# Audio tower attention: the output projection behind the next step's first key expansion, and the fourth maxima product in front of the numerators

## Chip, cores and metric

The kernel runs on one core of a Trainium2 chip. The metric is the device time of one execution in microseconds (us), from start to end; lower is better. Before the change the median of three runs is 627.41 us.

## The reference, cut to what matters

An audio tower: tokens from 64 clips (125 frames of 192 numbers each), one attention layer with positive random features, one feed-forward mixing layer. The change touches the attention only. Its core, with B = 64, S = 125, 12 heads of 16, M = 64 features:

```
def softmax_kernel(data, proj, is_query):
    data_dash = einsum('bhsd,md->bhsm', data_normalizer * data, proj)
    diag = 0.5 * data_normalizer ** 2 * sum(data * data, axis=-1, keepdims=True)
    if is_query: stab = max(data_dash, axis=-1, keepdims=True)
    else:        stab = max(data_dash, axis=(-2, -1), keepdims=True)
    return ratio * (exp(data_dash - diag - stab) + EPS)
qp = softmax_kernel(q, proj, is_query=True)
kp = softmax_kernel(k, proj, is_query=False)
d_inv = 1.0 / einsum('bhsm,bhm->bhs', qp, sum(kp, axis=2))
ctx = einsum('bhsm,bhsd->bhmd', kp, v)
out = einsum('bhsm,bhmd,bhs->bhsd', qp, ctx, d_inv)
h = h + out.reshape(B, S, DIM) @ Wo
```

## The kernel before

The order of every engine is written out by hand, and semaphores tie the engines together. After a token stage (to about 81 us) comes a software pipeline over the 64 clips: step t works on clip t for the maxima, on clip t-6 and t-7 for the expansions, t-9 for the context, t-10 and t-11 in pairs for the numerators and quotients, and t-13 for the projection. Steps 0 to 15 are written out (the ramp), steps 16 to 63 are a loop of eight steps in the body, and steps 64 to 77 are written out and joined with the first steps of the feed-forward pipeline, whose steps are `mix0`, `mix1`, `mix2`; after them the feed-forward part runs by itself. In the loop many waits and addresses need a register instruction on the engine's sequencer, which order lists show as ISA or REGISTER_ALU. In the written-out steps they do not.

In a step TensorE issues, in this order: the first key expansion (L881, keys of clip t-7 into bank B_X[0]); maxima product 0 (`dash`, L873, into one of two banks B_M, each of which must have been read by the maximum before last); the z transposes (L903); the second key expansion; in even steps three transposes back of nT (L912), in one step of four also a transpose of mxk (L918) for the stabiliser; product 1; twelve context products (L933); the first query expansion (L888); the product L944, whose squares give diag, into bank B_RAW; two transposes of rn (L952); in one step of four L960; product 2; the second query expansion; in odd steps 12 numerator products for two clips (L975, 24 records); product 3. Then `att1`, the part with the projection: rnT times w_vo (L989, also into B_RAW), which waits for ScalarE's rnT and for its squares sq of this step.

ScalarE has, in order: in even steps csum (L1024) and nT (L1028), then the first exponential of the keys kf (L1005), the copy zT (L1037), the second kf, the queries (L1010), sq (L1046), the copy rnT (L1050), the second queries. VectorE has maximum 0 (L1062), in even steps the reciprocal rden (L1072) and, in one of four, stab (L1078), maximum 1, in even steps rn (L1084), the context sum csqz (L1093), in one of four off (L1100), maxima 2 and 3, the sum dg_all (L1107), and in `att1` the addition of the projection to h_all (L1114). GpSimd splits the keys into kh and kl (L1181, L1187), for the context products two steps later, and SyncE sends csqz to cbd by DMA for the numerators.

In the joined steps the orders of TensorE and VectorE are att0, mix0, att1, mix1 (and mix2), so the projection and its addition stand behind `mix0`. There VectorE's f_z (L1541) needs GpSimd's f_rstd (L1653), and TensorE's transposes L1310 need f_z.

## Time and profile before

| | us |
|---|---|
| median of three runs | 627.41 |
| lowest, highest | 627.02, 627.60 |
| the profiled execution | 627.44 |
| its span in the profile | 625.6 |

| stage | from, to (us) | length |
|---|---|---|
| tokens, then the attention's ramp | 0, 133.57 | 133.57 |
| attention loop, steps 16 to 60 | 133.57, 302.41 | 168.84 |
| its last steps | 302.41, 317.59 | 15.18 |
| joined steps, to about the first of the last additions | 317.59, 366.00 | 48.41 |
| feed-forward part | 366.00, 625.60 | 259.60 |

Over the span the matmuls are busy for 93%, VectorE for 81%, ScalarE for 78% and GpSimd for 52%. All times are us from the start of the span. A row of a timeline gives start, duration, engine, line and operation, the tile written and those read, how many instructions are merged in it, and in brackets the idle time of the engine in front of it with what ended it. Matmuls overlap their neighbours, so the distance of two starts, not the duration, is what a matmul takes from TensorE.

### The profile page before, as it was taken

To read this page: it belongs to the slowest core of one execution; us is meant where nothing else is said; L and a number is where in the kernel's file an instruction comes from. 1 tells how busy PE (TensorE), PEld (TensorE's weight loads), DVE (VectorE), ACT (ScalarE), POOL (GpSimd) and SP (SyncE) were. 2 spreads that over 40 slices of the span, in tenths; PEclk is the share of its full clock that TensorE was granted. 3 is DMA by queue.
4 is the path that set the end of the run, shared out by engine and by line. 5 is a ranking of instruction groups with operands and counts; after the bars stand their busy time and mean duration, and the time that the engine had idled before them with its cause. 6 is when DMAs were issued, how large, how long until landed. Compare 5 with 4: busy or idle time off the path is not lost.

```text
span 625.6 us, 18614 instructions
## 1 busy us (share of the span) xinstructions
PE 582.9 (93%) x5421; PEld 472.9 (76%) x5421; DVE 509.8 (81%) x1618; ACT 485.5 (78%) x1485; POOL 325.6 (52%) x561
## 2 busy tenths in 40 slices
PE   5898689999999999999999989999999999999986
PEld 2564335677777777777777779998899989999974
DVE  1689878899999999999977788888888888888663
ACT  3889735988888888888897677887777787778763
POOL 2336774987777777777778233333333333333220
PEclk9999855999999999999999999999999999999999
DMA  4430000111111111111111000000000000000011
GB/s 122 123 81 14 5 2 1 18 15 16 14 13 13 13 13 13 13 13 13 14 15 16 8 0 23 25 27 26 25 21 24 25 27 25 25 21 24 26 32 38
DMA packets 71229, 15.23 MB, mean 24 GB/s; under 512 B 61535, under 2 KB 70884, under 8 KB 71176
## 3 DMA queue, kind: packets, MB, share of 16 engines
q1 hardware_dynamic: 70618, 14.49, 11.2%
q8 instruction: 21, 0.34, 0.2%
q14 instruction: 32, 0.26, 0.1%
q10 hardware_dynamic: 558, 0.14, 0.1%
HBM read 5.21 MB, written 6.14 MB: 18 GB/s over the span
## 4 chain that ended last, share of the span: by engine, by line
PE 69%; DVE 7%; ACT 7%; issue 4%; DMA 0%; ACTq 0%; SPq 0%; DVEq 0%
PE bank L1382 8%; PE bank L989 8%; PE bank L873 6%; PE bank L1327 6%; PE bank L1355 6%; PE bank L975 4%; PE bank L1368 3%; PE bank L881 3%; PE bank L1398 3%; PE bank L1399 3%; PE bank L1342 3%; PE bank L888 3%; PE bank L933 3%; PE bank L1310 2%; PE bank L912 2%
## 5 line engine op out<-in xcount | busy, mean ns | idle before, releaser
L1187 POOL TENSOR_TENSOR kl<-kf,kh 125x768 f16<-125x768 f32 x64 | 105.2, 1643 | 9.4 <-POOL kh L1181 0.3
L1005 ACT ACTIVATE kf<-bank,ln 125x384 f32<-125x384 f32 x128 | 75.3, 590 | 22.6 <-PE bank L881 22.3
L1062 DVE TENSOR_REDUCE mxk<-bank 125x6 f32<-125x384 f32 x128 | 67.5, 550 | 20.0 <-PE bank L873 19.8
L1447 ACT ACTIVATE f_prob<-bank,f_nmax 125x125 f32<-125x125 f32 x192 | 67.5, 363 | 7.4 <-DVE f_nmax L1525 6.8
L1181 POOL CAST kh<-kf 125x768 f16<-125x768 f32 x64 | 52.7, 824 | 37.5 <-ACT kf L1005 23.3
L1653 POOL TENSOR_TENSOR f_rstd<-f_vare,neg_half 125x1 f32<-125x1 f32 x64 | 36.9, 577 | 64.5 <-DVE f_vare L1529 64.0
L1062 DVE TENSOR_REDUCE mx_all<-bank 125x384 f32 (+1 forms) x128 | 67.3, 547 | 0.8 <-issue 0.2
L989 PE MATMUL bank<-w_vo,rnT 84*125 84x192 f32 x256 | 55.3, 339 | 10.0 <-ACT rnT L1050 8.5
L989 PEld LDWEIGHTS bank<-w_vo,rnT 84*125 84x125 f32 x256 | 40.5, 187 | 17.8 <-ACT sq L1046 13.2
L873 PE MATMUL bank<-w_q,ysT_all 84*125 84x384 bf16 x128 | 45.8, 364 | 2.2 <-DVE mxk L1062 1.1
L1493 DVE TENSOR_TENSOR h_all<-bank,h_all 125x192 f32 (+1 forms) x64 | 22.7, 355 | 30.2 <-PE bank L1399 29.8
L873 PE MATMUL bank<-w_ke,ysT_all 84*125 84x384 bf16 x128 | 46.6, 374 | 0.0
L888 PE MATMUL bank<-zT,w_qe 120*128 120x125 bf16 x384 | 43.0, 221 | 0.6 <-ACT kf L1005 0.5
L881 PE MATMUL bank<-w_ke,zT 120*125 120x384 bf16 x128 | 42.7, 337 | 0.0
L1436 ACT ACTIVATE f_mixT<-bank 128x375 f32<-128x375 f32 x32 | 15.5, 485 | 32.6 <-PE bank L1345 32.6
L1010 ACT ACTIVATE qf_odd<-bank,ln 128x375 f32<-128x375 f32 x64 | 36.8, 574 | 5.0 <-PE bank L888 3.7
L1355 PE MATMUL bank<-f_wh,f_zTh 128*125 128x224 f32 x128 | 40.6, 317 | 0.0
L1382 PE MATMUL bank<-f_zTh,f_wh 128*128 128x504 f32 x96 | 40.2, 419 | 0.0
L1413 ACT ACTIVATE f_zTh<-bank 128x250 fp32r<-128x250 f32 x64 | 24.4, 381 | 19.2 <-PE bank L1310 18.4
L1046 ACT ACTIVATE sq<-bank 125x384 f32<-125x384 f32 x64 | 31.6, 494 | 9.8 <-PE bank L944 9.8
L1447 ACT ACTIVATION_READ_ACCUMULATOR f_prob<-bank,f_nmax 125x1 f32 x192 | 39.1, 203 | 0.0
L1382 PE MATMUL bank<-f_zTh,f_wl 128*128 128x504 f32 x96 | 38.8, 405 | 0.0
(243 smaller groups left out, 2127.0 us busy)
## 6 DMA issues: line engine op xcount, KB each, us to landing
out<-h_all SPq DMA_DIRECT2D x64, 93.8 KB
xg<-in_x SPq DMA_DIRECT2D x16, 195.3 KB
cbd<-csqz SPq DMA_DIRECT2D x128, 24.0 KB, 1.9
f_w<-in_f_w SPq DMA_DIRECT2D x1, 304.0 KB
f_w<-in_f_w SPq DMA_DIRECT2D x2, 152.0 KB
wqk_a<-in_wq SPq DMA_DIRECT2D x1, 144.0 KB
wqk_a<-in_wk SPq DMA_DIRECT2D x1, 144.0 KB
wv_a<-in_wv SPq DMA_DIRECT2D x1, 144.0 KB
```

The lines of the kernel that those rows point to most:

```text
L873: nc.tensor.matmul(dash_bank(t, c)[0:S, 0:HALF], ysT_all[:, t, :], w[0:KY, (c % 2) * HALF:(c % 2 + 1) * HALF], start=True, stop=True).then ...
L881: nc.tensor.matmul(B_X[half][0:S, 0:HALF], zT[u % 2][:, 1, :], w_ke[:, half * HALF:(half + 1) * HALF], start=True, stop=True).then_inc(p[" ...
L888: last = nc.tensor.matmul(B_X[half][:, n * S:(n + 1) * S], w_qe[:, f:f + 128], zT[u % 2][:, 0, :], start=True, stop=True)
L989: last = nc.tensor.matmul(B_RAW[0:S, 0:DIM], rnT[(j - PJ) % 2][:, n, :], w_vo[:, n, :], start=(n == 0), stop=(n == 1))
L1005: nc.scalar.activation(kf[u % 2][:, half * HALF:(half + 1) * HALF], B_X[half][0:S, 0:HALF], ACT.Exp, bias=ln4[0:S, :]).then_inc(a["ek"], 1)
L1062: nc.vector.reduce_max(mx_all[:, t, c * HH:(c + 1) * HH] if c < 2 else mxk[:, j, (c - 2) * HH:(c - 1) * HH], dash_bank(t, c)[0:S, 0:HALF]. ...
L1181: nc.gpsimd.tensor_copy(kh[(j - KQ) % 2][0:S, :], kf[(j - KQ) % 2][:, :]).then_inc(g["kh"], 1)
L1187: nc.gpsimd.tensor_tensor(kl[(j - KQ) % 2][0:S, :], kf[(j - KQ) % 2][:, :], kh[(j - KQ) % 2][0:S, :], ALU.subtract).then_inc(g["kl"], 1)
L1327: last = nc.tensor.matmul(B_S[0:S, e * S:(e + 1) * S], ql[:, s, :], kr[:, s, :], start=False, stop=(e == NE - 1), skip_group_check=True)
L1355: nc.tensor.matmul(B_V[0:S, 0:DIM + NH], zpart(x, u, s)[:, 0:S], w[:, r, 2 * DIM:FW], start=(k == 0), stop=(k == len(PASSES) - 1), skip_gr ...
L1382: last = nc.tensor.matmul(B_TILE[(n + u) % 2][:, 0:G * SP], w[:, r, n * 128:(n + 1) * 128], zpart(x, u).rearrange("p b s -> p (b s)"), sta ...
L1447: last = nc.scalar.activation(prob[u][:, e, 0:S], B_S[0:S, e * S:(e + 1) * S], ACT.Exp, bias=nmax[u][:, e:e + 1], accum_out=prob[u][:, e, ...
```

## The change

`att1` is gone from TensorE and VectorE. The projection of clip b is issued one step later, in step b+14 instead of b+13 (`ATT_SKEW` 14; the transposes of rn and the copy rnT keep step b+13 as `RT`). On TensorE it stands behind the first key expansion and product 0, in front of the z transposes. On VectorE its addition stands behind maximum 0. Product L944 of a step now waits for that step's addition instead of the last one's, as both use B_RAW, and the projection waits for the squares of the step before. Besides, product 3 stands in front of the numerators. In the joined steps the projection stands in front of `mix0` of its step. There is one more joined step with a projection (77).

```
 def both(b, t):                       # TensorE; VectorE alike
     att0(b, b % 8, b // 8)
     mix0(t, t % 16, t // 16)
-    att1(b, b % 8, b // 8)
     mix1(t, t % 16, t // 16)
     mix2(t, t % 16, t // 16)
...
-    Z, KQ, CT, NU, BK, PJ = 6, 7, 9, 10, 11, ATT_SKEW
+    Z, KQ, CT, NU, BK, RT, PJ = 6, 7, 9, 10, 11, 13, ATT_SKEW
...
                 expand_k(t - KQ, j - KQ, 0)
             if there(t, BATCH):
                 dash(t, 0)
+            b = t - PJ
+            if there(b, BATCH):
+                pe.wait_ge(a["rnT"], b + 1)
+                pe.wait_ge(a["sq"], t if there(t - 1, BATCH) else BATCH)
+                if due(b) and not there(t - 1, BATCH):
+                    pe.wait_ge(d["h"], b)
+                for n in range(2):
+                    last = nc.tensor.matmul(B_RAW[0:S, 0:DIM], rnT[(j - PJ) % 2][:, n, :], w_vo[:, n, :],
+                                            start=(n == 0), stop=(n == 1))
+                last.then_inc(p["proj"], 1)
...
-                if due(t - PJ):
-                    pe.wait_ge(d["h"], t - PJ)
+                if due(t - PJ + 1):
+                    pe.wait_ge(d["h"], t - PJ + 1)
...
                 expand_q(t - KQ, j - KQ, 1)
+            if there(t, BATCH):
+                dash(t, 3)
             b = t - NU
...
                 last.then_inc(p["num"], 1)
-            if there(t, BATCH):
-                dash(t, 3)
```

In the attention loop, TensorE at the end of an odd step and the start of an even one, before:

```order
L888 MATMUL bank<-zT,w_qe 128x125 x2
L970 ISA
L975 MATMUL bank<-qf_even,cbd 32x126 [waits d_rn,cbd_in1,cbd_in0]
L975 MATMUL bank<-qf_even,cbd 32x126 x5
L975 MATMUL bank<-qf_odd,cbd 32x126 x6
L872 REGISTER_ALU
L873 MATMUL bank<-w_ke,ysT_all 125x384 [waits d_max]
L984 REGISTER_ALU
L985 REGISTER_ALU [waits a_rnT]
L989 MATMUL bank<-w_vo,rnT 125x192 [waits a_sq]
L989 MATMUL bank<-w_vo,rnT 125x192
L880 ISA
```

The same place in the changed kernel, where lines 863, 871, 878 and 895 are the old 873, 881, 888 and 989, and 977 the old 975:

```order
L862 REGISTER_ALU
L863 MATMUL bank<-w_ke,ysT_all 125x384 [waits d_max]
L972 ISA
L977 MATMUL bank<-qf_even,cbd 32x126 [waits d_rn,cbd_in1,cbd_in0]
L977 MATMUL bank<-qf_even,cbd 32x126 x5
L977 MATMUL bank<-qf_odd,cbd 32x126 x6
L870 ISA
L871 MATMUL bank<-w_ke,zT 125x384 [waits a_eq]
L862 ISA
L863 ISA [waits d_max]
L863 MATMUL bank<-w_q,ysT_all 125x384
L890 REGISTER_ALU
```

Product 3 has moved in front of the numerators, and the next step's expansion and product 0 in front of the projection, which follows behind the last row. In an even step the rows are these without the numerators. Product 0's wait for a maximum (d_max) is on a register instruction.

On VectorE, from the end of an odd step to the reciprocal of an even one, before:

```order
L1107 ISA [waits a_sq]
L1107 TENSOR_REDUCE dg_all<-sq 125x24
L1113 REGISTER_ALU
L1114 ISA [waits p_proj]
L1114 TENSOR_TENSOR h_all<-bank,h_all 125x192
L1061 ISA
L1062 ISA [waits p_dash]
L1062 TENSOR_REDUCE mx_all<-bank 125x6
L1071 REGISTER_ALU
L1072 RECIPROCAL rden<-bank 125x24 [waits p_back]
```

And after:

```order
L1101 ISA [waits a_sq]
L1101 TENSOR_REDUCE dg_all<-sq 125x24
L1050 ISA
L1051 ISA [waits p_dash]
L1051 TENSOR_REDUCE mx_all<-bank 125x6
L1060 REGISTER_ALU
L1061 ISA [waits p_proj]
L1061 TENSOR_TENSOR h_all<-bank,h_all 125x192
L1065 REGISTER_ALU
L1066 RECIPROCAL rden<-bank 125x24 [waits p_back]
```

The addition has moved from in front of maximum 0 to behind it.

## Rows read from the trace of the kernel before

**Rows 1.** Busy time of each engine in the loop, steps 16 to 60.

```profile
core 0: us, PE busy (x) PEld busy (x) DVE busy (x) ACT busy (x) POOL busy (x), PEclk, DMA share, GB/s
133.57:302.41 168.84, 161.95 (x2071) 134.27 (x2069) 152.39 (x376) 147.42 (x396) 124.94 (x143) 1.00 0.12 13
```

**Rows 2.** Waits in 133.5 to 310: total us, times, longest.

```profile
ACT kf L1005 <- PE bank L881: 17.9, 23, 0.8
DVE mxk L1062 <- PE bank L873: 15.9, 23, 0.8
PEld bank L989 <- ACT sq L1046: 12.5, 23, 0.7
```

**Rows 3.** Timeline, TensorE, steps 44 to 46 of the loop.

```profile
239.59 0.28 PE L903 MATMUL bank<-identb,zt_all 125*120 125x125 bf16 x2
...
243.64 0.28 PE L903 MATMUL bank<-identb,zt_all 125*120 125x125 bf16 x2
...
244.55 0.33 PE L944 MATMUL bank<-w_raw,ysT_all 84*125 84x384 bf16 x1
...
245.72 0.49 PE L975 MATMUL bank<-qf_odd,cbd 128*32 128x126 f32 x10
246.14 0.38 PE L873 MATMUL bank<-w_ke,ysT_all 84*125 84x384 bf16 x1
246.35 0.81 PE L989 MATMUL bank<-w_vo,rnT 84*125 84x192 f32 x4
247.00 0.33 PE L881 MATMUL bank<-w_ke,zT 120*125 120x384 bf16 x1
...
247.33 0.27 PE L903 MATMUL bank<-identb,zt_all 125*120 125x125 bf16 x2
...
250.18 0.91 PE L989 MATMUL bank<-w_vo,rnT 84*125 84x192 f32 x4 [0.50 <-ACT rnT L1050]
```

**Rows 4.** Timeline, VectorE, the same steps.

```profile
242.38 1.01 DVE L1062 TENSOR_REDUCE mxk<-bank 125x6 f32<-125x384 f32 x2
...
246.55 0.56 DVE L1062 TENSOR_REDUCE mxk<-bank 125x6 f32<-125x384 f32 x1 [0.70 <-PE bank L873]
...
249.71 1.01 DVE L1062 TENSOR_REDUCE mxk<-bank 125x6 f32<-125x384 f32 x2
```

**Rows 5.** Timeline, ScalarE, the same steps.

```profile
246.42 0.19 ACT L1024 ACTIVATE csum<-bank 128x3 f32<-128x3 f32 x1
...
249.68 0.37 ACT L1050 ACTIVATE rnT<-bank 84x250 f32<-84x250 f32 x1
```

**Rows 6.** Timeline, VectorE, a step of the ramp and a single maximum.

```profile
94.42 1.01 DVE L1062 TENSOR_REDUCE mxk<-bank 125x6 f32<-125x384 f32 x2
...
247.75 0.55 DVE L1062 TENSOR_REDUCE mx_all<-bank 125x384 f32 x1
```

**Rows 7.** Timeline, TensorE, the same step of the ramp.

```profile
95.02 1.04 PE L873 MATMUL bank<-w_q,ysT_all 84*125 84x384 bf16 x2 [0.45 <-DVE mxk L1062]
```

**Rows 8.** Timeline of the first joined step, TensorE, then ScalarE.

```profile
318.68 0.92 PE L989 MATMUL bank<-w_vo,rnT 84*125 84x192 f32 x4 [0.20 <-ACT rnT L1050]
...
318.52 0.56 ACT L1010 ACTIVATE qf_odd<-bank,ln 128x375 f32<-128x375 f32 x1
...
320.33 0.37 ACT L1037 ACTIVATE zT<-bank 120x250 bf16<-120x250 f32 x1
```

**Rows 9.** Timeline of joined steps, GpSimd, then VectorE.

```profile
327.10 1.64 POOL L1187 TENSOR_TENSOR kl<-kf,kh 125x768 f16<-125x768 f32 x1
328.70 0.56 POOL L1653 TENSOR_TENSOR f_rstd<-f_vare,neg_half 125x1 f32<-125x1 f32 x1
...
327.46 1.39 DVE L1541 TENSOR_SCALAR f_z<-h_all,f_mv,f_rstd 125x192 f32<-125x192 f32 x1
...
360.64 0.41 DVE L1541 TENSOR_SCALAR f_z<-h_all,f_mv,f_rstd 125x192 f32<-125x192 f32 x1
```

**Rows 10.** Waits in 317.5 to 366.

```profile
PEld bank L989 <- ACT rnT L1050: 3.6, 7, 1.1
```

**Rows 11.** Timeline of steps 75 and 76, TensorE, then VectorE.

```profile
358.74 0.92 PE L989 MATMUL bank<-w_vo,rnT 84*125 84x192 f32 x4 [0.82 <-ACT rnT L1050]
...
363.53 0.36 DVE L1114 TENSOR_TENSOR h_all<-bank,h_all 125x192 f32<-125x192 f32 x1 [1.28 <-PE bank L989]
```

More of the change, by code:

```diff
@@ L224, in both @@
                     mix0(t, t % 16, t // 16)
-                    att1(b, b % 8, b // 8)
                     mix1(t, t % 16, t // 16)
                     mix2(t, t % 16, t // 16)
-                joined(pe, att_step, mix_step, both)
+                joined(pe, att0, mix_step, both)
             @block.scalar
@@ L254, in _ @@
             def _(dve):
[L255 removed]
+                att0 = att["vector"](dve)
                 mix0, mix1 = mix["vector"](dve)
[L258 to L260 removed]
                 def mix_step(t, j, i):
@@ L268, in both @@
                     mix0(t, t % 16, t // 16)
-                    att1(b, b % 8, b // 8)
                     mix1(t, t % 16, t // 16)
-                joined(dve, att_step, mix_step, both)
+                joined(dve, att0, mix_step, both)
             @block.gpsimd
@@ L977, in step @@
                 last.then_inc(p["num"], 1)
-            if there(t, BATCH):
-                dash(t, 3)
-        def step1(t, k, i):
-            j, i = k % 4, 2 * i + k // 4
-            b = t - PJ
-            if there(b, BATCH):
-                pe.wait_ge(a["rnT"], b + 1)
-                pe.wait_ge(a["sq"], t + 1 if there(t, BATCH) else BATCH)
-                if due(b) and isinstance(b, int):
-                    pe.wait_ge(d["h"], b)
-                for n in range(2):
-                    last = nc.tensor.matmul(B_RAW[0:S, 0:DIM], rnT[(j - PJ) % 2][:, n, :], w_vo[:, n, :],
-                                            start=(n == 0), stop=(n == 1))
-                last.then_inc(p["proj"], 1)
-        return step, step1
+        return step
     def scalar(act):
@@ L1068, in step @@
                 maxima(t, j, i, 0)
+            b = t - PJ
+            if there(b, BATCH):
+                dve.wait_ge(p["proj"], b + 1)
+                nc.vector.tensor_tensor(h_all[:, b, 0:DIM], B_RAW[0:S, 0:DIM], h_all[:, b, 0:DIM], ALU.add)\
+                    .then_inc(d["h"], 1)
             b = t - BK
@@ L1108, in step @@
                     .then_inc(d["dg"], 1)
-        def step1(t, k, i):
-            j, i = k % 4, 2 * i + k // 4
-            b = t - PJ
-            if there(b, BATCH):
-                dve.wait_ge(p["proj"], b + 1)
-                nc.vector.tensor_tensor(h_all[:, b, 0:DIM], B_RAW[0:S, 0:DIM], h_all[:, b, 0:DIM], ALU.add)\
-                    .then_inc(d["h"], 1)
-        return step, step1
+        return step
     def gpsimd(pool):
```

25 lines of the change are left out of this document (9 added, 16 removed).

## Prediction

> **What bounds the kernel now.** I read the busy time by stage first: the attention loop (from product L944 of step 16 to that of step 60, 44 steps, a pattern of four) is nearly full on three engines at once, 162 us of matmuls, 152 of VectorE and 147 of ScalarE in 168.84 us [rows 1]. No share names the bound there, so I went to the waits of that stretch, and then to the timeline of one group of four steps. The waits [rows 2] show a ring: TensorE's projection L989 waits for ScalarE's work, 12.5 us on its weight loads, ScalarE's first key exponential waits for the expansion L881 that stands behind the projection, and VectorE waits 0.7 us for the fourth maxima product L873, 15.9 us in 23 waits. The timeline gives the places. I number the four maxima products and maxima of a step 0 to 3. Steps with odd t carry the numerators L975, even ones the transposes back L912. In an odd step product 3 stands behind 24 numerator records, and VectorE sits idle 0.70 us in front of its maximum at 246.55 [rows 4]. In an even step TensorE stands idle for 0.50 us until 250.18, since the projection waits for rnT, which ends at 249.68 + 0.37 = 250.05 [rows 3, 5]. A group of four steps lasts 168.84 x 4 / 44 = 15.35 us [rows 1].
>
> **What the order does in the loop.** Removed: nothing but a wait. Every engine issues the same matmuls and vector instructions. At the end of an odd step TensorE now has product 3, numerators, key expansion L881, product 0 of the next step, projection; before: numerators, product 3, projection, key expansion, product 0. The sum of these pieces is the same, so from one z transpose (L903) in an odd step to that of the even step I keep 247.33 - 243.64 = 3.69 us [rows 3]. Registers and waits are issued by the same sequencer in order, so behind a wait that holds, all that stands after it is late: projection, z transposes, second expansion, product 1 and the context products.
>
> In the even step the old stall goes: the key expansion leaves right behind product 3, and ScalarE gets its first exponential before its queue is empty, so its 23 waits for L881, 17.9 us [rows 2], become nothing there. But what is late next is product 0 of the odd step. It writes the bank that product 2 of the even step filled, and must wait for that maximum on VectorE. Before, the projection stood in front of product 0 and hid this wait. So the chain of two steps runs: maximum 2 of the even step (0.55 us [rows 6]; two in a row take 1.01, so one starts 0.46 behind the other [rows 4]), then the signal to TensorE, product 0, projection, z transposes, 3.69 us to the next even z transposes, and from there through transposes back, reciprocal, maximum 1, rn, context sum to maximum 2 again. That last piece is the same code in the same order except that the addition h_all stands earlier, where VectorE is free anyway; I read it as 249.71 - 247.33 = 2.38 us and, in the one step of four that also carries the stabiliser, 242.38 - 239.59 = 2.79 us [rows 3, 4].
>
> The prices of the head of the chain: the signal is seen in the ramp, where a maximum ending at 94.42 + 0.55 = 94.97 lets a waiting product start at 95.02, 0.05 us [rows 6, 7]. In the loop the wait of product 0 sits on a register instruction ahead of the product, as the wait on rnT did, and that one took 250.18 - 250.05 = 0.13 us [rows 3, 5]. I take 0.13, the row of the same form, and keep 0.05 as the low end. The product behind a stall takes 246.35 - 246.14 = 0.21 us, the projection 247.00 - 246.35 = 0.65 [rows 3]. So head = 0.55 + 0.13 + 0.21 + 0.65 = 1.54. Two pairs: 2 x (1.54 + 3.69) + 2.38 + 2.79 = 15.63 us for four steps, against 15.35: **0.28 slower**. With 12 groups in steps 16 to 63 that is **+3.4 us**. With the 0.05 us signal it is 15.47 and +1.5. At the other end stand the transposes back, which wait for nT, and nT for csum and the numerators. Their last record ended at 245.72 + 0.49 = 246.21, csum started at 246.42 when ScalarE came free [rows 3, 5]: 0.21 of slack. They now end 0.15 nearer to the z transposes, since product 3 is no longer between. That leaves about nothing for the signal; 0.04 us lost there in each pair would make +4.4.
>
> On the weight load of a product behind a stall the trace and a page can be set side by side. At 246.14 the product takes 0.21 us, where the one at 247.00 takes 247.33 - 247.00 = 0.33 for two in a row, 0.17 each [rows 3]. The Trainium skill (TensorE: Matmul & The Clock Gate, section "Step-by-step: what each phase is for") says that the engine pulls weight loads ahead of running matmuls within its queue. By that alone product 0 would cost 0.17, and the loop 1 us less; the row speaks against it where the queue had run dry.
>
> The moved addition on VectorE costs nothing: behind maximum 0 it waits for the projection, but the next item, the reciprocal, waits for the transposes back in any case, and those stand behind the projection. Product L944, which now waits for this step's addition, is reached 244.55 - 243.64 = 0.91 us behind the z transposes [rows 3]. In an odd step the addition stands behind four reductions, 4 x 0.46 behind the start of maximum 2, lasts 0.36 [rows 11], and so ends 2.2 behind that start, 0.66 behind the z transposes at 1.54. That is 0.25 us of cover; were it gone, each 0.1 us would cost 2.4 us over 24 odd steps. SP, GpSimd and the DMAs of cbd issue the same; the numerators move back by one product, 0.17 us.
>
> **The joined steps** (64 to 77, attention draining beside the feed-forward part) issue without loop registers, and no maxima products are left, so nothing replaces the stall. (a) Steps 64 to 69: the projection at 318.68 holds back the next key expansion, and ScalarE, through with its queries at 318.52 + 0.56, copies z only at 320.33 [rows 8]. With the expansion first, ScalarE goes on at once, and z follows a projection of 0.75 and its own 0.3: 319.8. That is 0.5 us at each of three even steps, 1.6 at most. But GpSimd works back to back there, and VectorE's f_z took 1.39 us at 327.46 because it ended only as GpSimd's kl did, 327.10 + 1.64 [rows 9]; at 360.64 it took 0.41. Kl does not move, so part is given back: I take -1.0, between 0 and -1.6. The SBUF rule of the Trainium skill (SBUF — State Buffer, section "Who interferes with whom") says that one of the two engines gets the shared port pair for a whole instruction and the other blocks. By that an earlier f_z inside kl gains nothing, and only one that starts in front of kl gains; the trace agrees. (b) The waits of the projection for rnT in 317.5 to 366 are 3.6 us in 7 [rows 10]; less 1.5 for three of them under (a) and 1.1 for the longest under (c), about 1.0 is left: -0.8. (c) Steps 75 and 76: TensorE stood 0.82 us in front of the projection at 358.74, and VectorE 1.28 us in front of the addition at 363.53 with the feed-forward work queued behind it [rows 11]. Both waits go; what is late next is z on ScalarE and f_z on VectorE, so of 2.1 us I take -1.4. (d) The last addition now stands in step 77: +0.4 (0.36 [rows 11]). Sum: -1.0 - 0.8 - 1.4 + 0.4 = **-2.8 us**, between -0.8 and -4.3. From 366 us on the code is the same, so the shift arrives whole. In the ramp (steps 0 to 15) the projection stands in front of the same z transposes as before; I take 0.
>
> **Sum.** +3.4 - 2.8 = +0.6 on the profiled execution's 627.44 us (span 625.6 and 1.8 around it), which is 0.03 above the median of the three runs: **628.0 us**.
>
> **Rivals.** *VectorE's ring costs more than the joined steps give back* (slower). Place: product 0 of the odd steps waiting for maximum 2. The sum is +4.4 in the loop and only -0.8 in the joined steps, if GpSimd pins VectorE there, 631.0. It decides from a group of 15.70 us with joined gains under 2.8. For it: no slack at nT, little at L944. Against it: both come out just positive. *The loop stays level and the joined steps give* (faster): the signal costs 0.05, +1.5, and the joined steps give 3.8: 625.1. For it: the ramp's row [rows 6, 7]. Against: the register in the loop. *The stalls simply vanish* (faster): 12.5 us of waits in 44 steps [rows 2] are 13.6 in 48; with 2.8 of the joined steps that gives 611.0. Against it stands that VectorE's ring needs 15.63 by the rows. *The change does not do what it says*: with product 3 in front of the numerators VectorE has maximum 3 earlier by 0.7 us, but the reciprocal of the next step waits for the transposes back all the same, so its idle time only moves. Then the swap alone gives 627.4, no change, and the sum above is all the projection's; that is the case I expect, so it has no chance of its own.
>
> **How the numbers follow.** A measurement of this kernel tells 0.2%, 1.25 us, from no change. Forecast (within 626.2 to 628.7): 0.42. Slower ring, 628.7 to 631: 0.35. Level loop, 625 to 626.2, and joined steps at their best, to 623.5: 0.19. Vanished stalls: 0.04. So faster 0.23, same 0.42, slower 0.35. The bounds of the two terms give 627.44 + 1.5 - 4.3 = 624.6 and 627.44 + 4.4 - 0.8 = 631.0; the ends together are rare, and the range that holds 8 in 10 is 625.3 to 630.5.
>
> **What would show it.** In the new profile, per group of four in the loop: 15.6 us from L944 to L944; product 0 of odd steps starting 0.13 us behind the end of the even step's third maximum after some 0.6 us of standing, 24 times; VectorE's 0.70 us in front of maximum 3 gone and waits in front of the maximum 0, the addition and the reciprocal of even steps instead; ScalarE waiting for the z transposes in odd steps, no longer for L881. In the joined steps no wait of the projection for rnT. Wrong if the group is under 15.4 (then the ring is shorter than I read), or if the joined steps end less than 1 us nearer to the loop's end.

## The result, and the profile after

| | kernel before | kernel after |
|---|---|---|
| median of the runs | 627.28 us (627.02 to 627.60, 4 runs) | 635.21 us (633.86 to 636.98, 4 runs) |
| ratio, 95% interval | 1 | 1.0107 (1.0076 to 1.0139) |
| profiled execution | 627.44 us, span 625.6 | 633.86 us, span 632.0 |
| start and ramp, to product L944 of step 16 | 133.57 | 134.57 |
| loop, L944 of step 16 to L944 of step 63 | 179.99 | 184.82 |
| mean group of four steps (steps 24 to 56) | 15.35 | 15.76 |
| L944 of step 63 to the 15th layer-norm statistics | 56.77 | 57.65 |
| from there to the end | 255.2 | 255.0 |

The change makes the kernel 7.9 us slower at the median, 1.1%. The forecast was 628.0, with 630.5 as the upper end. The span grew by 6.4 us: 4.8 in the loop, 0.9 in the joined steps, and 1.0 ahead of step 0, where the code is the same, less 0.2 behind the joined steps. A layer-norm statistic is one BATCH_NORM_STATS2 of VectorE in the feed-forward part; the n-th of them is a mark in time for the joined steps. Of the lines of the kernel after that are not named so far, L1087 is the context sum (L1093 before), L912 the transposes back and L1297 the transposes of f_z (L1310 before).

Busy time of each engine from step 16 to step 60 (columns as in [rows 1]), to be held against [rows 1]:

```profile
134.57:307.96 173.39, 161.97 (x2071) 131.95 (x2069) 159.80 (x376) 151.01 (x396) 124.72 (x143) 1.00 0.11 13
```

TensorE does the same 162 us of work, now in 173.39 us instead of 168.84. VectorE's busy time grows by 7.4 us with the same 376 instructions, so its share says nothing on its work. The waits of that stretch (total us, times, longest):

```profile
PEld bank L863 <- issue: 17.9, 22, 0.8
...
ACT zT L1026 <- PE bank L903: 17.6, 22, 1.0
...
PE bank L863 <- DVE mxk L1051: 11.4, 22, 0.6
DVE mx_all L1051 <- PE bank L863: 4.6, 22, 0.2
DVE rden L1066 <- PE bank L912: 4.4, 22, 0.2
```

Against [rows 2] the projection's wait for ScalarE, ScalarE's wait for the key expansion and VectorE's 0.7 us in front of maximum 3 are gone. In their place product 0 waits for VectorE's maximum 2, 22 times, and ScalarE waits for the z transposes behind it. Two heads of that chain on TensorE, 16 us apart:

```profile
214.73 0.33 PE L871 MATMUL bank<-w_ke,zT 120*125 120x384 bf16 x1
215.52 0.37 PE L863 MATMUL bank<-w_q,ysT_all 84*125 84x384 bf16 x1 [0.46 <-DVE mxk L1051]
215.73 0.81 PE L895 MATMUL bank<-w_vo,rnT 84*125 84x192 f32 x4
216.38 0.28 PE L903 MATMUL bank<-identb,zt_all 125*120 125x125 bf16 x2
...
231.17 0.37 PE L863 MATMUL bank<-w_q,ysT_all 84*125 84x384 bf16 x1 [0.50 <-DVE mxk L1051]
231.39 0.89 PE L895 MATMUL bank<-w_vo,rnT 84*125 84x192 f32 x4
232.12 0.28 PE L903 MATMUL bank<-identb,zt_all 125*120 125x125 bf16 x2
```

and on VectorE:

```profile
214.83 1.01 DVE L1051 TENSOR_REDUCE mxk<-bank 125x6 f32<-125x384 f32 x2
...
230.48 1.01 DVE L1051 TENSOR_REDUCE mxk<-bank 125x6 f32<-125x384 f32 x2
```

From maximum 2 to the z transposes the first head takes 216.38 - 214.83 = 1.55 us, which is the forecast's 1.54. The second takes 232.12 - 230.48 = 1.64. Groups take 15.62 and 15.88 us in turn. Product 0 of the first head starts 215.52 - 214.83 - 0.55 = 0.14 us behind the end of maximum 2.

In the joined steps, TensorE in front of the numerators of token pair 29 (step 69), and behind them:

```profile
340.09 0.34 PE L878 MATMUL bank<-zT,w_qe 120*128 120x125 bf16 x3
342.47 0.52 PE L977 MATMUL bank<-qf_even,cbd 128*32 128x126 f32 x10 [2.04 <-issue]
...
343.80 1.49 PE L895 MATMUL bank<-w_vo,rnT 84*125 84x192 f32 x4
345.08 0.53 PE L871 MATMUL bank<-w_ke,zT 120*125 120x384 bf16 x1
```

The projection takes 1.49 us where it took 0.81 to 0.89. The windows around it show why (last but two: the granted clock):

```profile
339.40:340.40 1.00, 1.00 (x20) 0.61 (x16) 0.85 (x5) 1.00 (x4) 1.00 (x1) 1.00 0.07 17
340.40:342.40 2.00, 0.03 (x1) 0.00 (x0) 1.64 (x7) 0.81 (x3) 1.85 (x4) 1.00 0.22 24
...
343.40:346.80 3.40, 3.40 (x26) 3.25 (x26) 1.61 (x6) 2.34 (x7) 0.91 (x2) 0.52 0.06 7
```

TensorE stood for 2 us, and soon after its clock was at 0.52 on the mean of a window of 3.4 us: 1.2 GHz instead of 2.4, but for the window's edge. "issue" as the releaser means that no engine held it. The numerators wait for cbd, which SyncE's DMAs fetch after VectorE's context sum:

```profile
338.67 0.43 DVE L1087 TENSOR_REDUCE csqz<-bank 128x90 f32<-128x270 f32 x1
```

That ends at 339.10, and the numerators start 3.37 us later. The DMA queues of 339.6 to 343.2 (busy tenths in 40 slices, then packets, MB and share by queue):

```profile
DMA  0000007016860000489200000000000000178500
...
q1 hardware_dynamic: 1200, 0.07, 18.7%
q8 instruction: 1, 0.02, 1.8%
```

One packet of code, 16 KB, starts in the seventh slice, at 340.15, and lasts 1.04 us; cbd's packets run in the slices from 340.32 to 340.68 and 341.04 to 341.4, the last few until 341.6. (Those at 342.7 to 343.1 belong to the next clip.)

### The profile page after: what moved, and what is told of

It is laid out like the page before. It is cut to its first block, busy times and chain, and to the rows that moved or that the text cites. A ratio compares the mean times of both kernels' runs of the same rounds, so it can differ in the third digit from the quotient of the medians.

```text
span 632.0 us, 18620 instructions
## 1 busy us (share of the span) xinstructions
PE 582.5 (92%) x5421; PEld 471.2 (75%) x5421; DVE 517.9 (82%) x1618; ACT 488.8 (77%) x1485; POOL 325.0 (51%) x561
## 4 chain that ended last, share of the span: by engine, by line
PE 69%; DVE 10%; ACT 4%; issue 3%; POOL 1%; POOLq 0%; DVEq 0%; ACTq 0%
PE bank L1369 8%; PE bank L863 7%; PE bank L1314 6%; PE bank L895 6%; PE bank L1342 6%; PE bank L977 4%; PE bank L1355 3%; PE bank L1385 3%; PE bank L871 3%; PE bank L1386 3%; DVE mxk L1051 3%; PE bank L1329 3%; PE bank L878 2%; PE bank L933 2%; PE bank L1297 2%
## 5 line engine op out<-in xcount | busy, mean ns | idle before, releaser
L1051 DVE TENSOR_REDUCE mx_all<-bank 125x384 f32 (+1 forms) x128 | 69.9, 552 | 8.0 <-PE bank L863 5.9
L1051 DVE TENSOR_REDUCE mxk<-bank 125x6 f32<-125x384 f32 x128 | 65.3, 551 | 1.6 <-PE bank L863 1.3
L895 PE MATMUL bank<-w_vo,rnT 84*125 84x192 f32 x256 | 53.7, 332 | 0.0
L871 PE MATMUL bank<-w_ke,zT 120*125 120x384 bf16 x128 | 44.7, 349 | 0.2
L895 PEld LDWEIGHTS bank<-w_vo,rnT 84*125 84x125 f32 x256 | 42.4, 189 | 2.5
L1026 ACT ACTIVATE zT<-bank 120x250 bf16<-120x250 f32 x64 | 24.7, 387 | 22.6 <-PE bank L903 22.5
L863 PEld LDWEIGHTS bank<-w_q,ysT_all 84*125 (+1 forms) x128 | 18.3, 144 | 28.4 <-issue 19.9
```

Source lines behind the costliest of these rows:

```text
L863: nc.tensor.matmul(dash_bank(t, c)[0:S, 0:HALF], ysT_all[:, t, :], w[0:KY, (c % 2) * HALF:(c % 2 + 1) * HALF], start=True, stop=True).then ...
L871: nc.tensor.matmul(B_X[half][0:S, 0:HALF], zT[u % 2][:, 1, :], w_ke[:, half * HALF:(half + 1) * HALF], start=True, stop=True).then_inc(p[" ...
L895: last = nc.tensor.matmul(B_RAW[0:S, 0:DIM], rnT[(j - PJ) % 2][:, n, :], w_vo[:, n, :], start=(n == 0), stop=(n == 1))
L1051: nc.vector.reduce_max(mx_all[:, t, c * HH:(c + 1) * HH] if c < 2 else mxk[:, j, (c - 2) * HH:(c - 1) * HH], dash_bank(t, c)[0:S, 0:HALF]. ...
```

## Experiments

Each run but after_again is one edited kernel. In what follows L is the loop as in the table above, J the stretch from step 63 to the 15th statistics, "landing" the time from the end of the context sum to the numerators of pair 29, "standing" TensorE's idle time in front of these. Some of the expectations call their place step 71 or "steps 71 and 73"; pair 29 belongs to step 69, pair 30 to step 71. All times are those of the profiled executions, but for medians and ratios. Where TensorE comes to the numerators late, as in joined_add_late, "landing" is its doing and not the DMA's.

| kernel | median | ratio to before | group | L | J | landing | standing | clock 0.50 in J |
|---|---|---|---|---|---|---|---|---|
| before | 627.28 | 1 | 15.35 | 179.99 | 56.77 | 3.01 | 0.28 | no |
| after | 635.21 | 1.0107 (1.0076 to 1.0139) | 15.76 | 184.82 | 57.65 | 3.37 | 2.04 | 3.4 us |
| after_again | 634.67 | 1.0130 (1.0097 to 1.0163) | 15.76 | 185.07 | 57.71 | 3.32 | 2.00 | 3.4 us |
| swap_alone | 627.93 | 1.0007 (0.9990 to 1.0024) | 15.34 | 180.40 | 56.50 | 2.70 | under 0.25 | no |
| move_alone | 629.57 | 1.0034 (1.0014 to 1.0054) | 15.62 | 183.44 | 55.90 | 2.70 | 1.37 | no |
| old_joined | 631.48 | 1.0066 (1.0042 to 1.0091) | 15.76 | 184.94 | 56.45 | 2.71 | under 0.25 | no |
| joined_alone | 627.21 | 0.9995 (0.9980 to 1.0010) | 15.35 | 179.99 | 56.19 | 2.70 | 1.38 | no |
| waits_early | 632.26 | 1.0064 (1.0045 to 1.0082) | 15.66 | 185.76 | 56.08 | 2.70 | 1.37 | no |
| rn_late | 632.83 | 1.0075 (1.0050 to 1.0100) | 15.85 | 185.97 | 56.03 | 2.70 | 1.38 | no |
| half_even | 630.26 | 1.0035 (1.0011 to 1.0058) | 15.36 | 180.21 | 58.17 | 3.80 | 2.47 | 3.4 us |
| half_odd | 636.51 | 1.0134 (1.0081 to 1.0187) | 15.76 | 184.86 | 56.67 | 3.35 | 2.02 | no |
| hold_clock | 635.51 | 1.0136 (1.0113 to 1.0160) | 15.76 | 184.95 | 59.46 | 3.90 | 2.57 | 3.4 us |
| hold_69 | 633.39 | 1.0078 (1.0056 to 1.0099) | 15.76 | 184.99 | 56.70 | 3.32 | 0.83 | no |
| pad | 639.01 | 1.0154 (1.0115 to 1.0194) | 15.75 | 185.31 | 58.77 | 3.52 | 2.19 | 6.8 us |
| add_late | 633.65 | 1.0083 (1.0056 to 1.0110) | 15.76 | 184.92 | 58.12 | 4.35 | 1.66 | no |
| joined_add_late | 626.76 | 0.9983 (0.9962 to 1.0005) | 15.35 | 180.00 | 56.66 | 3.21 | under 0.25 | 3.4 us |
| combined | 631.52 | 1.0072 (1.0041 to 1.0102) | 15.57 | 184.91 | 55.88 | 2.70 | 1.37 | no |

### Which part costs: swap_alone, move_alone, old_joined, joined_alone

swap_alone is the kernel before with

```diff
                 expand_q(t - KQ, j - KQ, 1)
+            if there(t, BATCH):
+                dash(t, 3)
             b = t - NU
...
                 last.then_inc(p["num"], 1)
-            if there(t, BATCH):
-                dash(t, 3)
```

> The kernel before with one edit: product 3 in front of the numerators; the projection stays at the end of the step. Theory A (VectorE's ring: product 0 of the odd step waits for the even step's maximum 2, and only the projection's move bares that wait): VectorE's 0.7 us in front of maximum 3 move to the next reciprocal, the loop group stays at 15.35 us (+-0.05), total 627.3 (+-0.7). Theory B (the numerators, one product of 0.17 us later, run nT, csum and the transposes back late): the group grows by up to 2 x 0.17 = 0.34 us, 12 groups, 631.

move_alone is the kernel after with these four lines the other way round.

> The kernel after with product 3 put back behind the numerators; the projection stays in its new place. Theory A: the chain from maximum 2 over product 0 and the projection is the same as in the kernel after, group 15.76, total 635 (+-1.5). Theory B: the slowdown belongs to the swap, group 15.35 to 15.45, total 629 or less.

The windows of eight groups, steps 24 to 56 (columns as above), first of swap_alone, then of move_alone, then of the kernel after:

```profile
165.59:288.31 122.72, 117.75 (x1508) 97.37 (x1506) 112.06 (x274) 107.24 (x288) 90.74 (x104) 1.00 0.11 13
```
```profile
164.97:289.90 124.93, 116.63 (x1507) 96.39 (x1505) 112.07 (x274) 108.22 (x288) 90.72 (x104) 1.00 0.11 13
```
```profile
166.04:292.08 126.04, 117.75 (x1508) 95.94 (x1505) 116.16 (x274) 109.82 (x288) 90.69 (x104) 1.00 0.11 13
```

The swap alone costs nothing: theory A as expected, B falls. The move alone costs (124.93 - 122.79) / 8 = 0.27 us a group (122.79 is the kernel before's window of the same steps). The two together cost 0.41, so that the swap, harmless by itself, costs another 0.14 once the projection has moved; neither theory had that. It lies in the odd steps, 4.08 and 4.20 us instead of 4.02 and 4.14. There the numerators, one product later, leave nT later: its last part ends 0.09 us ahead of the transposes back with the swap, 0.22 without, and the three transposes take 0.39 us to the next product instead of 0.33. This is the slack at nT that the forecast's high end spoke of. That it makes the 0.14 is read from these rows; no run changes nT alone.

In old_joined the joined steps keep their old order behind the new loop; joined_alone is the reverse:

```diff
                 def both(b, t):
                     att0(b, b % 8, b // 8)
                     mix0(t, t % 16, t // 16)
-                    att1(b, b % 8, b // 8)
...
+            if isinstance(t, int) and BATCH < t < BATCH + PJ + 1:
+                step1(t - 1, k - 1, i)
```

(`att1` is called `step1` inside the attention's code), with the last two lines behind product 0 on TensorE and behind maximum 0 on VectorE.

> The kernel after, but in the joined steps (65 to 77) the projection and its addition stand where they stood before, behind the first part of the feed-forward step. Theory J (in the joined steps the addition in front of the reciprocal and the context sum sends cbd's DMA late, TensorE stands 2.4 us and its granted clock falls): no wait over 1 us in front of the numerators of the joined steps, granted clock 1.00 throughout them, loop still 4.9 us longer, total 631.5 to 632.5. Rival K (the fall of the clock is a matter of the loop's longer group or of chance, and the joined order is as good as before): total within 1 us of the kernel after, 635, clock falls here too.

> The kernel before up to step 64; in the joined steps (65 to 77) the projection and the addition stand where the kernel after has them. The loop is the old one, group 15.35. By the profiles of the kernels with the new joined order the stretch from step 63 to the 15th layer-norm statistics takes 0.9 us less than the old order when the clock stays and 0.9 more when it falls. Theory: 626.4 (+-0.5) without the fall, 628.3 with it. Rival (the prediction's term, -2.8, was right and the loop's phase spoiled it): 624.5.

old_joined keeps the loop's 184.94 us and has J of 56.45, and its clock stays at 1.00, which is what theory J expected and rival K not. But the new joined order by itself does not bring the clock down: move_alone has it and keeps 1.00. Of the loss at the median, 4.3 us stay with the old joined order. joined_alone has J of 56.19, against 56.50 of swap_alone with the old order. It cannot be told from the kernel before, where 626.4 was expected. The new joined order, left undisturbed, gives 56.0 us (mean of move_alone, rn_late, waits_early, joined_alone and combined) against 56.5 (swap_alone and old_joined): -0.5, not -2.8.

### Is it the ring: rn_late, half_even, half_odd, combined

rn_late puts rn, in the steps with maxima, behind maximum 2:

```diff
                 maxima(t, j, i, 2)
+                normalise(t, j, i)
                 maxima(t, j, i, 3)
```

> The kernel after, but VectorE's rn of the even steps (0.42 us from its start to the next item's) stands behind maximum 2 instead of in front of it. Same work, same results. Theory A: maximum 2, and with it product 0, projection and z transposes, come 0.42 us earlier in each of 24 pairs; the group goes from 15.76 to 14.92 us, or to the 14.8 us at which TensorE is full; up to -10 us, less what becomes late next; I expect 626 to 630. Theory B (the numerators' side, nT and the transposes back, sets the group): the wait in front of product 0 shrinks, another takes its place, total 634 to 636.

Waits of its eight groups:

```profile
DVE off L1098 <- PE bank L863: 3.5, 8, 0.4
...
PEld bank L944 <- DVE h_all L1070: 1.8, 8, 0.2
```

It became slower, 15.85. In the step with the stabiliser, maximum 2 cannot start earlier, since off in front of it waits for product 2. And rn now stands in front of the addition, for which product L944 waits: the 0.25 us of cover that the forecast counted there is used up, and 0.2 more. So the run failed to shorten the ring and lengthened its neighbour, met neither theory, and told nothing on the ring itself. The next two do. They take maximum 2 over the first 32 of each head's 64 columns, and leave the others out:

```diff
+            m = M // 2 if c == 2 and j % 2 == 0 and not isinstance(t, int) else M
...
-                                 dash_bank(t, c)[0:S, 0:HALF].rearrange("p (h m) -> p h m", m=M), AX).then_inc(d["max"], 1)
+                                 dash_bank(t, c)[0:S, 0:HALF].rearrange("p (h m) -> p h m", m=M)[:, :, 0:m], AX)\
+                .then_inc(d["max"], 1)
```

(half_even; half_odd has j % 2 == 1).

> The kernel after, but in the loop's even steps VectorE takes maximum 2 over half of each head's 64 columns, so the reduction is some 0.2 us shorter (the maxima of those steps are not the reference's). Theory A (the ring over maximum 2 of the even step and product 0 of the odd one sets the loop): product 0 starts 0.2 us earlier in 24 pairs, the group goes from 15.75 to 15.35 us, less what is late next; loop up to -4.8 us, total 630 to 632. Rival (another engine or the transposes back set the group): the loop stays within 0.5 us of the kernel after's 184.8 us from step 16 to step 63.

> The same cut of maximum 2, in the odd steps instead: the same amount of VectorE's work less, but off the ring of theory A, which expects that VectorE only waits 0.2 us longer in front of the even step's maximum 0 and the group stays at 15.75 us, loop 184.8, total as the kernel after. Rival (VectorE's whole work sets the loop, wherever it is cut): the same gain as with the cut in the even steps.

The same window (steps 24 to 56) of half_even, then of half_odd:

```profile
164.59:287.46 122.87, 117.78 (x1508) 95.89 (x1506) 112.93 (x274) 110.03 (x288) 90.89 (x104) 1.00 0.11 13
```
```profile
168.36:294.42 126.06, 117.75 (x1507) 95.97 (x1505) 114.02 (x274) 109.82 (x288) 90.71 (x104) 1.00 0.11 13
```

0.2 us off maximum 2 in even steps takes 0.40 us off a group. The same 0.2 off the odd steps takes nothing. The loop goes at the pace of the ring over the even step's maximum 2; the same work less of VectorE in the odd steps changes nothing. The total of half_odd lies 1.3 us above the kernel after's; in its profile the ramp ends 2.3 us later.

combined takes move_alone, the early waits of the next section, and puts the context sum behind maximum 2 where j == 2:

```diff
                 maxima(t, j, i, 2)
+                if j == 2:
+                    context(t, j, i)
                 maxima(t, j, i, 3)
```

> Three pieces together: the projection in its new place, product 3 behind the numerators again (0.12 us less a group), TensorE's waits of the projection in front of product 0 (0.09 us less), and in every second even step VectorE's context sum behind maximum 2 instead of in front of it, which starts product 0 up to 0.34 us earlier, of which some 0.25 can be kept before product L944 waits for the addition. Theory A: 15.76 - 0.12 - 0.09 - 0.25 = 15.30 us for a group against 15.35 of the kernel before, loop -0.6, joined steps -0.5 (late landing or not: up to +1), total 626.2 (+-1). Rival (the gain from the context sum's place goes to the wait of L944 or of the numerators for cbd, as with rn): group 15.55, total 629.

The waits of its eight groups:

```profile
PE bank L863 <- ACT rnT L1044: 4.4, 8, 0.6
...
PE bank L863 <- DVE mxk L1056: 3.9, 8, 0.5
```

15.57: the rival's number, by another way. In the steps with the earlier maximum product 0 now waits for rnT, whose wait I had put in front of it; the kernel before's stall has come back. Its L is 184.91 all the same, since the first eight steps of the loop take 33.4 us instead of the kernel after's 31.5, as they do in waits_early below (33.3). No version of this loop came under 15.34.

### The odd and even groups: waits_early

The order of TensorE's instructions has, in the first half of the loop's eight steps,

```
456 L863 MATMUL bank<-w_q,ysT_all 125x384
457 L890 REGISTER_ALU
458 L895 MATMUL bank<-w_vo,rnT 125x192 [waits a_sq,a_rnT]
```

and in the second

```
634 L863 MATMUL bank<-w_q,ysT_all 125x384
635 L895 MATMUL bank<-w_vo,rnT 125x192 [waits a_sq,a_rnT]
```

```diff
+            if there(b, BATCH) and there(t, BATCH):
+                pe.wait_ge(a["rnT"], b + 1)
+                pe.wait_ge(a["sq"], t)
             if there(t, BATCH):
                 dash(t, 0)
```

> The kernel after, but in the steps with maxima products TensorE waits for rnT and for sq in front of product 0 instead of behind it; both semaphores are long there, so that only the place of the register instruction changes: in the first half of the loop's eight steps it stood between the awaited product 0 and the projection, which starts 0.09 us later there. Theory: every group takes 15.61 us instead of 15.61 and 15.86 in turn, 6 groups x 0.24 = 1.4 us less than the kernel after in this set. Rival (the difference of the halves comes from the queue of DMAs or from ScalarE): groups still alternate, no gain.

Its window of steps 24 to 56:

```profile
167.17:292.47 125.30, 116.92 (x1507) 95.79 (x1505) 115.58 (x274) 110.03 (x288) 90.85 (x104) 1.00 0.11 13
```

Groups of 15.64 and 15.69 instead of 15.62 and 15.88: the long ones lost 0.19 of 0.26. One register instruction between the product that ends a wait and the next matmul costs 0.1 us here (0.09 and 0.11 in the two odd steps of a group); the other 0.07 us of the long groups are not traced. L is longer all the same, by two steps of the loop's first round, 21 and 23, where the numerators wait for cbd:

```profile
163.85 0.52 PE L982 MATMUL bank<-qf_even,cbd 128*32 128x126 f32 x10 [1.25 <-issue]
```

A 16 KB packet of code ran from 161.4 to 162.6 there, beside cbd's. It is the picture of step 69. The median is 2.4 us under after_again's, but that is not the register's gain: L grew by 0.7 us, and J fell by 1.6, since here the packet of step 69 is through early and the clock stays.

### The joined steps: after_again, hold_clock, hold_69, pad, add_late, joined_add_late

> The kernel after once more, unchanged, beside the other kernels of this set. In its first profile the two matrices cbd of pair 29 (step 71) landed 3.37 us behind the context sum's end instead of 2.70, TensorE stood 2.3 us in front of the numerators, and its granted clock was 0.50 for some 3.5 us behind that; three other kernels' profiles with the same joined order or the old one show 2.70 and a clock of 1.00. Theory C (a late landing by chance, and the clock's fall behind it, made 2 us of the loss): here the landing takes 2.70 and the clock stays, the total falls to 631 to 632. Theory D (the drop belongs to this kernel): clock 0.50 again at the same place, 634 to 636.

TensorE's timeline of after_again:

```profile
341.53 0.52 PE L977 MATMUL bank<-qf_even,cbd 128*32 128x126 f32 x10 [2.00 <-issue]
```

Theory D: the late landing and the fall of the clock belong to this kernel, not to chance. The packet of code starts 0.22 us ahead of cbd's in both its profiles, while in move_alone it is through before them (TensorE's timeline of move_alone):

```profile
339.30 0.52 PE L975 MATMUL bank<-qf_even,cbd 128*32 128x126 f32 x10 [1.37 <-issue]
```

Then 14 matmuls meant to fill the time of standing:

```diff
                 c = pairs(i, j, NU)
+                if isinstance(t, int) and t == 71:
+                    pe.wait_ge(d["rn"], c)
+                    for n in range(14):
+                        nc.tensor.matmul(B_R[0:S, 0:DIM], ysT_all[:, BATCH - 1, :], w_raw[:, 0:DIM],
+                                         start=True, stop=True)
```

> The kernel after with 14 more matmuls of 192 columns in step 71 alone, in front of the wait for cbd, into columns that the numerators write anew; their results are not used. They fill some 1.1 us of a stretch in which TensorE stands 1.6 to 2.3 us. Theory C or D (TensorE's standing still in front of the numerators of step 71 lets its clock fall, price 2.1 us): clock 1.00 throughout the joined steps in the profile; if the kernel after shows the fall in this set, this one is 2 us faster, 631 to 632.5; if it doesn't, the two are equal. Rival (the clock falls for another reason, or the added matmuls delay the numerators): no faster than the kernel after, up to 1 us slower.

They went to pair 30, behind the fall, and J grew by 1.8 us, so this run says nothing on the cause. Put right, with t == 69:

> The kernel after with 14 more matmuls of 192 columns (some 1.1 us) ahead of the numerators of pair 29, which is issued in step 69; the run before it that meant to do this put them two steps later, into step 71, where TensorE hardly stands. Theory: TensorE's standing still of 2.0 us or more in front of the numerators of pair 29 is what lets its clock fall; with the matmuls in it some 1 us of it is left, the clock stays at 1.00 from step 63 to step 80, the landing of cbd stays late (3.3 us), and the stretch from step 63 to the 15th statistics takes 56.7 us instead of 57.7; total 1 us under the kernel after, 633.7. Rival (the fall does not depend on that standing): clock 0.50 for 3.4 us there as before, 57.7 us, 634.7.

TensorE's timeline in hold_69, and then its window from 345 to 352:

```profile
345.93 1.32 PE L974 MATMUL bank<-w_raw,ysT_all 84*125 84x192 bf16 x14
348.08 0.52 PE L982 MATMUL bank<-qf_even,cbd 128*32 128x126 f32 x10 [0.83 <-issue]
```
```profile
345.00:352.00 7.00, 6.17 (x94) 5.19 (x94) 4.10 (x17) 4.85 (x15) 5.42 (x6) 1.00 0.14 16
```

The landing is as late as before, 3.32, the clock stays at 1.00, J is 56.70, as expected. So of the 1.6 us that the kernel after's J has over the undisturbed new order (57.65 against 56.0), the late landing makes 0.7 and the clock 1.0 (57.65 - 56.70). The median is 1.3 us under after_again. half_odd confirms the price and weakens the cause: with 2.02 us of standing its clock did not fall either, and J was 56.67. So what the fall costs is shown, and that the shorter standing prevented it in hold_69 is likely, not shown.

pad asks whose code the packet is: 64 waits, which become 32 instructions more, on a semaphore of GpSimd at the head of TensorE's attention code. The expectation calls it long set; the profile has it set at 85.25 us, just as TensorE reaches the first of them.

```diff
     def tensor(pe):
+        for _ in range(64):
+            pe.wait_ge(g["zero"], 1)
```

> The kernel after with 32 more semaphore instructions on TensorE at the head of its attention code, on a semaphore that is long set; they move TensorE's later code by 32 instructions in memory and cost some 1.6 us of its sequencer where it has slack. In the three profiles of the kernel after and of its close kin one 16 KB packet of the queue for instructions runs from 0.2 us before to 0.6 to 1.3 us behind the start of cbd's packets of pair 29, cbd lands 0.6 to 1.2 us late, TensorE stands 2.2 to 2.8 us, and its clock falls to 0.50 for 3.4 us; where that packet runs 0.7 us or more ahead of them, cbd lands in 2.70 us and the clock stays. Theory F (it is that packet, and it is TensorE's code): it moves by 1 us or more, cbd lands in 2.70 us, clock 1.00 in the joined steps, total 632 (+-1). Rival (it is another engine's code, or the landing is late for another reason): packet, landing and clock as in the kernel after, 634.5 to 636.

The packet did not move (0.22 us ahead of cbd's), landing, standing and fall came as in the kernel after. The instructions come 0.106 us apart, each with a record of 0.051 us, and TensorE stands for them:

```profile
88.80 0.87 PE L865 MATMUL bank<-w_q,ysT_all 84*125 84x384 bf16 x2 [3.92 <-POOL cbd L1114]
```

I had put 1.6 us for them, from the records' length alone; they take 3.5, from 85.28 to 88.80 us. (The releaser in the row is a later update of the same semaphore, which no wait needed.)

Since the packet stayed where it was, it would not be TensorE's code. Against that, between one such packet and the next the kernel after has 194 to 325 of TensorE's records, 257 on the mean of the eight stretches up to the loop's first round, and 211 to 303 from step 64 on, where VectorE's number runs from 20 to 104. But rn_late changes only VectorE's order, and its packet starts 18.9 us behind L944 of step 63, as move_alone's does (18.7), and not 20.8 us behind it as in the kernel after. Whose code it is stays open, and with it why the packet comes 2 us later here than in move_alone. No run moved the packet on purpose, so that it makes cbd land late is argued from the two coming together.

add_late puts the addition of the joined steps behind the context sum:

```diff
+            if not there(t, BATCH):
+                gather(t, j, i)
             if j == 0 and there(t - 4, BATCH):
```

> The kernel after, but in the joined steps VectorE's addition stands behind the context sum instead of in front of the reciprocal. Theory: the context sum of step 70, and with it cbd's transfer, comes 0.35 us earlier; TensorE stands 0.35 us less in front of the numerators of steps 71 and 73; if the clock still falls, the total is 0.5 us under the kernel after, 634; if 1.9 us of standing no longer lets it fall, 632. Rival (the addition's place costs nothing, as the prediction had it): no change, 634.7.

> The kernel before up to step 64, the new place of the projection in the joined steps, and there the addition behind the context sum. Theory: 0.35 us less of standing in front of the numerators of steps 71 and 73 than with the new joined order alone (627.2 in the last set, -0.4 against the kernel before): -0.7 more, 1 us under the kernel before, 626.3. Rival: what the addition gives to cbd it takes from the feed-forward part, which waits for it: no gain over the kernel before.

In add_late the context sum came 0.75 us later, not 0.35 earlier, and the packet of code hit again: landing 4.35, but no fall of the clock. In both kernels the projection has to wait for the late addition, for 0.86 us in each; in joined_add_late the clock falls behind that (its TensorE timeline, then its window of the fall), in add_late it does not:

```profile
333.09 0.89 PE L989 MATMUL bank<-w_vo,rnT 84*125 84x192 f32 x4 [0.86 <-DVE h_all L1116]
```
```profile
333.90:337.30 3.40, 3.40 (x48) 2.56 (x46) 2.06 (x8) 2.21 (x5) 3.13 (x4) 0.50 0.19 22
```

joined_add_late's median is the lowest of all, 626.76, but the interval of the ratio, 0.9962 to 1.0005, holds 1. No version was found that is certainly faster than the kernel before.

## Why the prediction was wrong

**What the loop is bound by: right.** The old stalls went, product 0 of the odd step waits for maximum 2, the head is 1.55 us against 1.54. half_even and half_odd show the ring itself. The waits in front of maximum 0 and the reciprocal came as written, 0.2 us each; the one in front of the addition did not appear.

**The price of the loop: mis-sized, +3.4 forecast, +4.8 measured (step 16 to 63; 0.41 us a group, +4.9 for twelve).** The short groups are right, 15.62 against 15.63. Two things were missing. First, every second group takes 0.26 us more, 0.13 on the mean, 1.5 us in all, and 0.19 of the 0.26 go with a register instruction between product 0 and the projection (waits_early); I had priced the register form of the wait in front of product 0, but not looked for the next one behind it. Second, the slack at nT: it was seen and put into the high end, "about nothing", and swap and move apart show 0.14 us a group for it. That the short groups still came out at 15.62 is luck: move_alone, without that cost, has short groups of 15.49, so my sum was 0.14 too high elsewhere.

**The joined steps: wrong in sign, -2.8 forecast, +0.9 measured, outside its range of -0.8 to -4.3.** Four things were found, the first two of them steps that failed.

(1) *"part is given back: I take -1.0"* and *"rnT waits, -0.8"*: at the fourth statistics the new order is 1.7 us ahead (move_alone 13.88 us behind step 63, swap_alone 15.60), at the fifth it is 0.1 behind (19.50 and 19.44): all of it is given back. Three things take it (move_alone against swap_alone): a wait of VectorE for ScalarE's f_zTh 1.0 us, f_z 0.5, and the addition, which now stands behind f_z, 0.3. The first is the largest, and in the kernel after it is the same (its rows, TensorE, ScalarE, VectorE, and last GpSimd):

```profile
333.71 0.52 PE L977 MATMUL bank<-qf_even,cbd 128*32 128x126 f32 x10 [0.24 <-issue]
...
334.62 0.17 ACT L1013 ACTIVATE csum<-bank 128x3 f32<-128x3 f32 x1 [0.36 <-PE bank L977]
...
336.00 0.29 DVE L1520 TENSOR_TENSOR f_zTh<-bank,f_zTh 64x125 fp32r<-64x125 f32 x1 [1.78 <-ACT f_zTh L1400]
...
336.51 1.22 DVE L1528 TENSOR_SCALAR f_z<-h_all,f_mv,f_rstd 125x192 f32<-125x192 f32 x1
...
335.97 1.64 POOL L1174 TENSOR_TENSOR kl<-kf,kh 125x768 f16<-125x768 f32 x1
```

The numerators of pair 28 start when cbd has landed, 2.70 us behind their context sum. The transposes of f_z stand behind them on TensorE, and f_zTh stands behind csum and nT, which need them, on ScalarE. The forecast had nothing on this path. Then f_z opens in the middle of GpSimd's kl and ends 0.1 us behind it, which the forecast had as its bound of zero. The Trainium skill's rule that VectorE and GpSimd lock a shared port pair against each other for a whole instruction (SBUF — State Buffer, section "Who interferes with whom") agrees with the 1.22 us, three times the 0.41 of [rows 9]. The waits of the projection for rnT are gone, as forecast, but VectorE's waits for f_zTh, 7.4 us in 5, stand in their place, where the kernel before has none.

(2) *"the DMAs of cbd issue the same"*: they do, but nothing hides them any more; this is also what holds pair 28 under (1). From the context sum to the numerators of pair 29 it takes 2.70 or 2.71 us in seven of the seventeen profiles and never less. The second transfer is issued 0.66 us behind the sum, which leaves 2.04; the Trainium skill's fixed cost of about 2 us for a transfer of any size (SBUF — State Buffer, section "The DMA setup-cost knee (why "@ 1 MiB" ≠ asymptote)") agrees. With the projection's waits gone TensorE reached the numerators before that: it stood 1.37 us in front of pair 29 and 0.37 in front of pair 30 (move_alone), where the old order has less than 0.25 (swap_alone). This was late next, and I had not priced it.

(3) *Steps 75 and 76, -1.4*: from the 11th to the 15th statistics move_alone gains 1.3 us on swap_alone: right. The +0.4 of the last addition no run sets apart.

(4) The late landing beside the packet of code, +0.7, and the fall of the clock, +1.0, were in no case of mine. Together: -0.5 + 0.7 + 1.0 = +1.2 against the old order's 56.5, and +0.9 against the 56.77 of the kernel before's profile, where cbd of pair 29 landed 0.3 us late as well (3.01).

**The swap alone gives no change: right** (1.0007). **"From 366 us on the code is the same, so the shift arrives whole": right**, 255.0 against 255.2 us.

**Left over.** The profiled execution explains 6.4 us, the medians differ by 7.9. Ahead of step 0, in code that is the same, the profiled executions of all kernels but pad spread by 3.6 us, 81.7 to 85.3 (L944 of step 0). The ramp behind it takes 51.1 to 51.7 us in all but three, and 53.6 to 55.7 in rn_late, hold_69 and combined, whose clock falls to 0.50 once more behind 117 us. The remaining 1.4 us are not traced.

The range went wrong in its upper end: 631.0 was the sum of the high loop and the poor joined steps, and neither bound had room for a cost that none of its rows showed.

## What to carry to other kernels

Behind a wait that empties an engine's queue every instruction of its sequencer counts, register arithmetic too: list what is issued up to the next real work in each round of an unrolled loop, not only in one. When a stall is removed, ask of every transfer with a fixed latency how much of it the stall had hidden, and look at where TensorE will stand next. Work that is pinned to something else's pace (here f_zTh to the numerators and their DMA, and f_z to GpSimd) turns an earlier start into an earlier wait.

## What was not expected of the hardware

- A 16 KB packet on the queue for instructions, 0.9 to 1.5 us long, goes with a late landing of a DMA whose packets start beside it: 3.32 to 4.35 us instead of 2.70, in eight profiles of eight. In the kernel before the packet ended 0.1 us ahead of cbd's, and the landing was 3.01. In the kernel after such packets run up to 163 us, that is into the loop's first eight steps, then none while the loop repeats, and again from 328 us on, in the joined steps.
- In the joined steps TensorE's granted clock fell to 0.50 (1.2 GHz) after standing 2.0 to 2.6 us in front of pair 29 in five of six profiles, after 1.4 to 1.7 us there in none of six, and in joined_add_late after only 0.86 us in front of the projection. add_late stood 0.86 us there too, then 1.66 in front of pair 29, and kept 1.00. The length of one standing alone does not tell. A stretch of 3.4 us at 0.50 cost 1.0 us of time here.
- TensorE's instructions that do nothing but wait, on a semaphore that is already set, came 0.106 us apart, twice the length of their records, 0.051 us: 3.5 us for some 32 of them.
